# Scores of two retention heads issued together, and the splits of late weights cut into pieces between the maxima's parts

### What does this kernel compute?

```python
x = x + xattn(layernorm(x), ctx, ctx, mask, ...)        # 16 heads, softmax over the keys
# retention, 4 heads: keys of 64, values of 128
q = (x @ Wq.T).reshape(B, T, 4, 64)   # k likewise; v, g: 4 x 128
q, k = rotary(q, k); gamma = 1.0 - exp2(-5.0 - arange(4))
attn = einsum('bhid,bhjd->bhij', q, k) * decay          # gamma ** (i - j), i >= j
o = attn @ v                                            # (the state carries it over chunks of 64)
o = o * rsqrt(mean(o * o, -1) + EPS) * gnorm_w
x = x + (o * g * sigmoid(g)).reshape(B, T, 512) @ Wo.T
# experts
w = softmax(xn @ gate_w + gate_b); w = w * (w >= 0.1); w = w / sum(w)
x = x + sum_e w[:, e] * (xn @ expert_w[e] + expert_b[e])
```

### Which lines change?

GpSimd's subtractions are cut in halves, and GpSimd waits at three places: for the sixth and seventh cut of the maxima, and for the tokens of the first half of the attention. TensorE's first turn waits for the retention weights alone, and the gate's products for all splits. The scores of heads 2 and 3, 4 and 5, 6 and 7 (numbered over both batches) are issued one after the other, ahead of values that stood between them. The second turn of the retention's output goes to a bank of its own. VectorE's last decay product moves behind the third layer norm's first half.

```diff
-SPLITS = ["ret", "gate", "exp0", "exp1"]
+SPLIT_RET = 3
+SPLIT_EXPERT = (6, 9)
+SPLIT_ALL = 11
...
-    return n % 2 if n < TWO_BANKS else TB
+    return OTHER_BANK.get((kind, t), TB) if n >= TWO_BANKS else n % 2
...
+OTHER_BANK = {("y", 1): RET_BANKS[1]}
...
-            def split_late():
+            def split_late(after):
...
                 pool.tensor_copy(ret_high[:, :, :], w_ret[:, :, :]).then_inc(s["split"], 1)
                 pool.wait_ge(s["split"], 1)
-                pool.tensor_tensor(ret_low[:, :, :], w_ret[:, :, :], ret_high[:, :, :].bitcast(F32), ALU.subtract).then_inc(s["split"], 1)
+
+                def ret_rest(c):
+                    pool.tensor_tensor(ret_low[:, c, :], w_ret[:, c, :], ret_high[:, c, :].bitcast(F32), ALU.subtract).then_inc(s["split"], 1)
+
+                def exp_whole(c):
+                    pool.tensor_copy(exp_high[:, c, :, :], w_exp[c]).then_inc(s["split"], 1)
+                    pool.wait_ge(s["split"], SPLIT_EXPERT[c])
+
+                def exp_rest(c, i):
+                    some = slice(i * NE // 2, (i + 1) * NE // 2)
+                    pool.tensor_tensor(exp_low[c][:, some, :], w_exp[c][:, some, :], exp_high[:, c, some, :].bitcast(F32), ALU.subtract
+                                       ).then_inc(s["split"], 1)
+
+                ret_rest(0)
+                after(0)
+                ret_rest(1)
...
+                exp_whole(0)
+                exp_rest(0, 0)
+                after(1)
+                exp_rest(0, 1)
+                exp_whole(1)
+                exp_rest(1, 0)
+                after(2)
+                exp_rest(1, 1)
+
+            def between_cuts(i):
+
+                if i < 2:
+                    pool.wait_ge(*only.at("max_cut", 6 + i))
+                else:
+                    pool.wait_ge(s["at_ready"], QT)
...
-                split_late()
+                split_late(between_cuts)
...
-                before = len(turns) - 1 if len(turns) < TWO_BANKS else len(turns)
+                before = len(turns) - 1 if len(turns) < TWO_BANKS or (kind, t) in OTHER_BANK else len(turns)
...
-                pe.wait_ge(s["split"], 2 * len(SPLITS))
+                pe.wait_ge(s["split"], SPLIT_RET)
...
                 project_ret(TT - 1, 0)
+                ret_scores(2)
+                ret_scores(3)
                 ret_values(0)
                 for r in range(2, RH):
-                    ret_scores(r)
                     ret_values(r - 1)
...
                 ret_scores(RH)
+                ret_scores(RH + 1)
...
                 def logits(t):
+                    pe.wait_ge(s["split"], SPLIT_ALL)
...
                 turn_y(0)
-                ret_scores(RH + 1)
                 turn_y(1)
                 retention_out(0)
                 retention_out(1)
                 ret_values(RH)
-                for r in range(RH + 2, NB * RH):
-                    ret_scores(r)
-                    ret_values(r - 1)
+                ret_values(RH + 1)
+                ret_scores(RH + 2)
+                ret_scores(RH + 3)
+                ret_values(RH + 2)
                 turn_xn("n3", 0)
...
-                second_stream(0, [lambda: None, lambda: decay_weights(RH + 2), lambda: decay_weights(RH + 3)])
+                second_stream(0, [lambda: decay_weights(RH + 2)])
+                decay_weights(RH + 3)
```

More of the change, by code:

```diff
@@ L698, in split_late @@
                 pool.wait_ge(s["split"], 1)
-                pool.tensor_tensor(ret_low[:, :, :], w_ret[:, :, :], ret_high[:, :, :].bitcast(F32), ALU.subtract).then_inc(s["split"], 1)
+                def ret_rest(c):
[10 more added lines that the diff above has]
+                ret_rest(1)
                 pool.wait_ge(s["late_loaded"], 16 * LATE_LOADS)
                 pool.tensor_copy(gate_high[:, :, :], w_gate[:, :, :]).then_inc(s["split"], 1)
-                pool.wait_ge(s["split"], 3)
+                pool.wait_ge(s["split"], SPLIT_RET + 1)
                 pool.tensor_tensor(gate_low[:, :, :], w_gate[:, :, :], gate_high[:, :, :].bitcast(F32), ALU.subtract).then_inc(s["split"], 1)
                 pool.wait_ge(s["experts_loaded"], 32)
[L705 to L708, removed]
+                exp_whole(0)
[11 more added lines that the diff above has]
+                    pool.wait_ge(s["at_ready"], QT)
             with pool.If(fast > 0):
@@ L743, in _ @@
                 stream_and_bias()
-                split_late()
+                split_late(lambda i: None)
                 late_roots()
@@ L1161, in turn_y @@
                     pe.wait_ge(s["y_ready"], RH * QT * (t // QT) + (RH if t % QT == 0 else RH * QT) + (RH // 2 if t % QT == 0 else 0))
-                    turn("y", t, bank[:, TB, :], y_tok[:, t, :], 4)
+                    turn("y", t, bank[:, turn_bank("y", t), :], y_tok[:, t, :], 4)
                 def logits(t):
+                    pe.wait_ge(s["split"], SPLIT_ALL)
                     taken("n3", t)
@@ L1536, in take_y @@
                 def take_y(t):
-                    take_turn("y", t, yT[:, :, t * P:(t + 1) * P], bank[:, TB, :].rearrange("p (f q) -> p f q", f=4), scale=gn[:, 0:1])
+                    take_turn("y", t, yT[:, :, t * P:(t + 1) * P], bank[:, turn_bank("y", t), :].rearrange("p (f q) -> p f q", f=4), scale=gn[:, 0:1])
                 def gate_exp(t):
```

### What did one profiled run look like?

How to read it: one execution, slowest core, us unless ns; L and a number is a source line. 1 busy time by engine, 2 the same in 40 slices (tenths; PEclk the granted TensorE clock), 3 DMA queues, 4 the chain that set the end, 5 groups by cost and what they waited for, 6 DMA issues and landing times.

```text
span 220.1 us, 5923 instructions
## 1 busy us (share of the span) xinstructions
PE 202.3 (92%) x2452; PEld 136.4 (62%) x2452; DVE 146.7 (67%) x291; ACT 108.4 (49%) x231; POOL 67.6 (31%) x64
## 2 busy tenths in 40 slices
PE   8898998899999999969979999989999997999990
PEld 8466654464667666625646665667888885767570
DVE  3484579985782948896898345678755526596792
ACT  2225756595783858845868973423263240211000
POOL 8317967090450500999920010010030103010000
PEclk9999999999999999996999999999999999999999
DMA  6979683354097670920000000000000000000001
GB/s 186 284 200 303 214 228 84 99 146 119 3 225 157 216 289 4 300 87 4 1 4 3 3 3 0 0 4 0 0 0 3 0 1 0 3 1 25 27 27 30
DMA packets 15794, 18.07 MB, mean 82 GB/s; under 512 B 2640, under 2 KB 14864, under 8 KB 15760
## 3 DMA queue, kind: packets, MB, share of 16 engines
q1 hardware_dynamic: 14464, 17.28, 26.8%
q10 hardware_dynamic: 1296, 0.34, 0.8%
HBM read 9.79 MB, written 0.52 MB: 47 GB/s over the span
## 4 chain that ended last, share of the span: by engine, by line
PE 70%; DVE 13%; DMA 4%; issue 3%; ACT 3%; SPq 3%; POOL 0%; DVEq 0%; ACTq 0%
PE bank L861 10%; PE bank L956 10%; PE bank L938 10%; DVE cneg L1788 4%; PE bank L818 4%; PE bank L804 4%; PE bank L1006 3%; PE bank L1157 3%; PE bank L1045 3%; DMA ctxT<-in_ctxT 3%; PE bank L1049 3%; PE bank L1177 3%; PE bank L1046 2%; DVE mpart L1813 2%; PE bank L1179 2%
## 5 line engine op out<-in xcount | busy, mean ns | idle before, releaser
L1788 DVE TENSOR_REDUCE cneg<-bank 128x1 f32<-128x896 f32 x64 | 67.6, 1088 | 24.8 <-PE bank L861 24.8
L1466 ACT ACTIVATE prob<-bank 128x512 f32<-128x512 f32 x112 | 64.3, 600 | 17.6 <-PE bank L938 16.3
L938 PE MATMUL bank<-qstack,kstack 100*32 100x256 bf16 x896 | 44.3, 276 | 0.9 <-ACT prob L1466 0.5
L861 PE MATMUL bank<-kstack,qstack 97*32 97x448 bf16 x512 | 37.6, 361 | 3.6 <-DVE cneg L1788 1.9
L938 PEld LDWEIGHTS bank<-qstack,kstack 100*32 100x32 bf16 x896 | 24.0, 97 | 19.8 <-ACT prob L1466 3.1
L956 PE MATMUL bank<-prob,vals 128*32 128x256 f32 x448 | 35.2, 386 | 0.0
L596 POOL TENSOR_TENSOR nw<-nw,halves 128x2 f32<-128x2 f32 (+1 forms) x10 | 8.2, 824 | 85.6 <-DVE nw L1671 59.8
L861 PEld LDWEIGHTS bank<-kstack,qstack 97*32 97x32 bf16 x512 | 12.5, 97 | 11.4 <-DVE cneg L1788 5.7
L2022 DVE SCALAR_TENSOR_TENSOR x_in<-bank,nwts,x_in 128x256 f32<-128x256 f32 x32 | 15.5, 483 | 1.1
L956 PEld LDWEIGHTS bank<-prob,vals 128*32 128x32 f32 x448 | 12.8, 110 | 4.6 <-issue 3.0
L804 PE MATMUL bank<-ctxT,wk 128*128 128x448 f32 x32 | 13.8, 555 | 0.9 <-DMA ctxT<-in_ctxT 0.9
(11 more groups left out here) (175 smaller groups left out, 325.4 us busy)
## 6 DMA issues: line engine op xcount, KB each, us to landing
kstack<-kpart SPq DMA_DIRECT2D x21, 224.0 KB
w_late<-in_w_ret SPq DMA_DIRECT2D x1, 1536.0 KB, 6.4
mask_all<-in_mask SPq DMA_DIRECT2D x2, 512.0 KB, 4.2
ctxT<-in_w_exp SPq DMA_DIRECT2D x1, 1024.0 KB, 5.3
kpart<-in_w_exp SPq DMA_DIRECT2D x1, 1024.0 KB, 9.1
ctxT<-in_ctxT SPq DMA_DIRECT2D x2, 448.0 KB, 5.4
ctxT<-in_ctxT SPq DMA_DIRECT2D x1, 896.0 KB, 8.0
qstack<-acc SPq DMA_DIRECT2D x12, 64.0 KB, 3.4
```

Source lines behind the costliest of these rows:

```text
L861: mm = pe.matmul(out[j4:j4 + COLS, :], qstack[0:MROW + 1, h, b, qt * P + j4:qt * P + j4 + COLS], kstack[0:MROW + 1, b, h, half_ * HC:(half ...
L938: mm = pe.matmul(out[j4:j4 + COLS, hh * NQ:(hh + 1) * NQ], kstack[0:KROWS, b, h, kt * P + j4:kt * P + j4 + COLS], qstack[0:KROWS, h, b, :] ...
L1466: act.activation(prob[:, n % PROBS, :], bank[:, c.score_bank(u, jj), :], ACT.Exp).then_inc(c["prob_ready"], 1)
L1788: dve.tensor_reduce(cneg[:, st % 2, i:i + 1], bank[:, pair:pair + 2, 0:HC], AXXY, ALU.max, negate=True).then_inc(c["max_read"], 1)
```

### How fast was the old version?

| what | value |
|---|---|
| time, median of 3 | 223.57 us (222.64 to 225.8) |
| the profiled execution | 221.97 us, span 220.1 us |
| TensorE matmuls busy | 202.3 us, 92% |
| VectorE busy | 146.7 us, 67% |
| ScalarE busy | 108.4 us, 49% |
| GpSimd busy | 67.6 us, 31% |
| L1813 in the chain of work that ended last, 88 to 180 us | 5.6% |
| L1813's cast at 120.17 us, with no GpSimd work beside it | 0.17 us |

### What was predicted before the run?

VectorE's maxima were taken to set the pace first, and a nearly always busy TensorE the tail. 223.6 - 6.5 (holds 4.8, clock 1.7) - 2 (tail) = 215.1 us, range 212.3 to 219.0.

### Faster or slower?

Faster: a run takes 3.4% less time than it did.

The changed kernel takes 214.81 us, median of four runs (214.09 to 216.47), against 223.1 us (221.72 to 225.8) for the kernel before: a ratio of 0.9658, with a 95% interval of 0.9573 to 0.9744. One of the four runs of the kernel before, 225.8 us, was in a slower state and is left out of the ratio, which sets 222.64 beside 215.04 us (means): 7.6 us. The profiled execution took 215.03 us, its span 213.2 us.

What follows compares the result with a forecast made beforehand.

Steps and rivals of the forecast that it cites:

- The holds: In the maxima, two VectorE casts held until a GpSimd split ended; freeing them was to gain 3.17 + 1.64 = 4.8 us.
- Why the pieces free it: At the maxima's cuts, first pieces by halves of measured times were to end before the casts: 94.6 before 94.66, first narrowly.
- The clock: In the maxima, TensorE came back at a granted clock of 0.59 for 4 us; some 1.7 us were to be regained.
- The tail: In the tail, where TensorE is nearly always busy, pairs, freed normalization and second bank, less a wait, were to gain 2 us.
- TensorE's waiting: In the tail, values behind the first pair were to wait for VectorE's decay products and give back perhaps 0.5 us.
- The pairs of scores: In the tail, a pair was to cost what one head does; three more pairs, worth up to 0.85 us each.
- The norm: In the tail, the last decay product was no longer to hold up the third normalization, which had waited 0.94 us.

### Why was the prediction right, and where its sizes were off?

- **The main cause.** Two of VectorE's casts of the maxima were held until GpSimd's long weight subtraction ended, for 3.34 and 1.81 us instead of 0.17. TensorE paused behind both and came back at a low clock behind the first. The change cuts the subtractions and makes GpSimd wait for the cut of the maxima between the pieces. With GpSimd's subtractions alone changed (pieces and waits), and the tail as before, the kernel took 216.77 us, a ratio of 0.9755 (0.9711 to 0.98) to the kernel before; the whole change has 0.9658. With the tail alone changed (the order of the scores, the second bank, the moved decay product) it took 221.6 us (ratio 0.996, interval to 1.0002).
- **The holds: as forecast.** I counted 3.17 + 1.64 = 4.8 us from two rows of the timeline whose ends fell together. After the change the casts take 0.16 us, so 3.18 + 1.65 = 4.83 us are gone. With the first subtraction put back in one piece, the cast at 94.72 was held 3.41 us again and the kernel took 219.11 us.
- **Why the pieces free it: half seen.** I said that the pieces would end before the casts begin. The first didn't: it took 3.48 us, more than half of 6.74, and ended 0.06 us after the cast began. It cost nothing because GpSimd then waits and the cast gets in. With the same pieces and no waits the cast took 3.48 us, until the second piece ended, and the kernel took 222.16 us (ratio 0.9962). I named the waits, but gave the gain to the pieces ending in time; the runs show that it needs both.
- **The clock: right in kind, its size varies.** I put 1.7 us on the stretch at a granted clock of 0.59. The last cut of the maxima comes 6.13 us earlier, of which the holds are 4.83, so 1.3 us are left for it. With one piece put back, TensorE was busy 1.31 of 4 us, then ran at the lower level of 1.2 GHz (granted clock 0.50) for 4 us, and the next cut came 2.28 us later than the hold explains. With the cast replaced by a maximum over one element, the hold was 3.16 us and TensorE was busy 1.30 of 4 us, but the clock stayed at 1.00: from the held cut to the next it took 13.12 us, against 14.92 in the kernel before, where the clock fell, and 10.39 without a hold. By that pair the fall cost 1.8 us. At this place four of the five profiles with a hold show the fall and neither of the two without one does, so the pause is part of its cause, but isn't enough; what else decides stays open.
- **The tail: right in kind, too large.** I counted 2 us; the first turn of the third norm gained 1.52 us beyond what came before it. The term that was mis-sized is TensorE's waiting, for which I charged 0.5 us behind the first new pair. It waited 0.17 us there, 0.40 us for ScalarE between the turns for the retention's output, which now follow each other, and that output, and 0.79 us for a decay product behind the last pair: 1.36 us. The pairs of scores themselves cost what I read, 0.71 us for four matmuls. How the 1.52 us divide among the pairs, the bank and the moved product no run shows. The norm is freed as forecast: its last step began 1.22 us after GpSimd's inverse root was ready before (175.50 beside 174.28), and 0.24 us after it in the changed kernel (167.34 beside 167.10).
- **The sum.** 6.13 + 1.52 = 7.65 us at that turn, where I had 8.5; in the profiled execution a fall of the clock between 180 and 184 us took some of it back, and the span is 6.9 us shorter. The ratio of the times stands for 7.6 us, and the runs with the subtractions alone and the tail alone add up to 5.4 + 0.9 = 6.3, within its interval (5.7 to 9.5). The medians, 223.1 and 214.81 us, lie 8.3 us apart, where I had 215.1 for the second. That closeness is partly luck: I counted 6.5 us for holds and clock, where the profiles show 6.13, and 2 us for the tail, where they show 1.52; and the difference of medians is larger than the spans show.

### What carries over to other kernels?

When a VectorE operation of 0.17 us lasts some microseconds, look at whether it ends with a GpSimd operation; the two ends falling together are the sign. Cutting the long operation into pieces that follow each other at once wasn't enough here: the cast lasted 3.48 us, until the next piece ended. Let GpSimd wait, between the pieces, for the event that it must not disturb. Changing the cast's form only moved the wait (3.16 us) to the two-input subtraction behind it.

### What did the runs show of the hardware that I had not expected?

- With two pieces of GpSimd's subtraction back to back, a cast that began 0.06 us before the first piece ended was held until the second ended and lasted 3.48 us. With GpSimd made to wait behind the same piece, a cast that met its end as closely lasted 0.16 us.
- A one-input maximum over SBUF passed in 0.15 us beside GpSimd's subtraction, and a two-input subtraction was held 3.16 us in the same stretch.
- The fall of the clock does not follow each pause. With the cast replaced by the maximum, TensorE was busy 1.30 of 4 us at 96 to 100 us and the granted clock stayed 1.00 at 100 to 104; after the next such pause (1.40 of 4 us) it was 0.50, the level of 1.2 GHz. In the changed kernel's tail a fall came behind 1.09 and 1.36 us busy of 2 and 2; the kernel before had 0.83 and 1.76 of 2 and 2 in the same place and kept 1.00. There eight matmuls of the retention's output took 1.89 us in the kernel before, and 3.24 in the changed one at the lower level.
